# V copied without its bias, and attention scores six quarters behind the maxima

## The chip, the cores and the metric
One NeuronCore of a Trainium2 chip runs the whole program. The metric is the device time of one execution in microseconds (us); lower is better. Engines are named as in the profile: PE (TensorE), DVE (VectorE), ACT (ScalarE), POOL (GpSimd) and SP (SyncE, which here only issues DMAs).

## The reference, cut to what matters
Two pre-norm layers over x of shape (2, 512, 256), all in float32: softmax attention with 16 heads of 16, a routed feed-forward net (8 experts, top 2, and a shared expert), decayed linear attention, and a second routed net (8 experts, top 1).

```python
x = x + _L0_attn_ref(_layernorm(x, axis=-1), Wq, bq, Wk, bk, Wv, bv, Wo, bo)
x = x + _L0_ffn_ref(_layernorm(x, axis=-1), ...)
x = x + _L1_attn_ref(_layernorm(x, axis=-1), ...)
x = x + _L1_ffn_ref(_layernorm(x, axis=-1), ...)
# softmax attention
v = (x @ Wv.T + bv).reshape(B, S, NH, HD).transpose(0, 2, 1, 3)
probs = jax.nn.softmax(scores, axis=-1)
ctx = jnp.einsum('bhqk,bhkd->bhqd', probs, v)
return ctx.transpose(0, 2, 1, 3).reshape(B, S, NH * HD) @ Wo.T + bo
```

Each row of `probs` sums to one, so a bias added to every row of V appears once, unchanged, in `ctx`.

## The kernel before, in words
Every engine runs its own list of instructions in order; semaphores tie them. A PSUM bank has a count of fills and drains: `wait_filled` is a reader's wait for PE, `wait_free` PE's wait for the last reader of the bank's former content. `plan` fixes which bank each product takes, in the order of PE's list.

**The head.** SP loads x, the weights and the biases. DVE and ACT normalise batch 0, PE transposes it (`transposes(0, 0)`, L1495), ACT copies it to XT (L833), and PE projects q and k (`project`, L1525). PE runs `WARM` small bf16 products of the identity before (`keep_warm`, L1544), which nobody reads. Each projection is split into three bf16 parts (ACT L840 and L845, DVE L1090, POOL L698), and `move_part` (L538) has SP send the parts to the rows of QP and KP where attention reads them: 36 DMAs for batch 0 (`move_pair(0, 0)`, `(0, 1)`, `(2)`), then 36 for batch 1 (`move_pair(4, 0)`, `(4, 1)`, `(6)`). A `move_pair` is 12 DMAs of 64 KB for a group of heads, or 12 of 128 KB for `move_pair(2)` and `(6)`.

**Attention.** The work is cut into 8 units u (a batch and 4 heads each), each into 4 quarters. The loop over q (`quarter_of`) interleaves stages with fixed lags. In quarter q, PE computes four products q.k of unit q//4 for the row maxima (`maxima`, L1570), DVE reduces them (L1117). After a unit's last quarter DVE makes three bf16 parts of the negated maxima (L1127 to L1130), PE transposes them one quarter later (L1611), ACT copies them to NMT (L877) and SP sends them to three extra rows of QP (L574). Only then can the unit's scores be made: `LAG` quarters after the maxima, PE computes the transposed scores with the maxima already subtracted (L1605), ACT takes the exponential (L870), and a quarter later PE multiplies by V (L1624). One quarter on come the transposes of the context (L1632) and DVE's division (L1141, L1142), then `ctxT` (ACT L895) and the output product. So with LAG = 7 quarters 0 to 6 hold maxima alone, 7 to 31 both maxima and scores, 32 to 38 scores alone. Maxima and scores alternate head by head where both are there. PE waits for the DMA of NMT at a unit's first score. In quarters 0 and 1 PE also projects V of batch 1, in 2 to 5 q and k of batch 1, and in quarter `LAG - 1`, when nothing of that is there, it runs 28 of the unread products.

**SP in the same loop.** For each unit it waits for NMT and sends it; after the first it also issues `move_pair(4, 0)` and `(4, 1)`, after the second `move_pair(6)`. From quarter `BULK` = 12 it issues one or two pieces a quarter of the next layer's weights (L557, 352 KB each), then of the zeroing of `sorted_x` (L560), each once the scores of that quarter are filled.

**Later stages.** `combine` (L1350) adds the gathered expert rows to x; `take_moments` (L1059) then takes the mean and variance of each tile for layer 1. `plan_linear` names the banks of linear attention. The last net runs 12 tiles (`expert_tiles`, L1766 to L1794); from tile 6 the second half's expert is copied into one of two slots by SP (`copy_expert`, L602), the slots of `ed` (down weights) being freed by `down_products` of the tile two before. The last two tiles' `turn_hidden` (L1753) and `down_products` (L1704) stand after all else.

Of the kernel before, what the change touches and what calls it, by code (L numbers as in the profile page):

```python
# [50 lines left out]
LAG = 7  # L51
# [86 lines left out]
WARM = 36  # L138
# [12 lines left out]
def plan_linear(u):  # L151
# [44 lines left out]
def plan():  # L196
# [70 lines left out]
    for i in range(FOUND, NT1 + 2, 2):  # L267
        for key, lag in (("ex", 0), ("eh", 2), ("eg", 0), ("ed", 2)):
            for j in (i - lag, i - lag + 1):
                if FOUND <= j < NT1:  # L270
                    u.add((key, 1, j))
                    if key == "eg":
                        u.add(("eu", 1, j))
    return u
# [9 lines left out]
def two_layers(nc, d):  # L284
    uses = plan()
    ctx = ExitStack()
    with ctx:
# [22 lines left out]
        def part(region, at, *shape, dt=F32):  # L310
# [9 lines left out]
            elif len(shape) == 3:  # L320
# [12 lines left out]
        bv_row = part(R2, 7424, H)  # L333
# [9 lines left out]
                  "ed": [part(R3, 2048 + 1024 * i, I1 // P, H) for i in range(2)]}  # L343
# [54 lines left out]
        bias_col = sb("bias_col", [P, 4, KT])  # L398
# [39 lines left out]
        copied = {kind: sems(f"copied_{kind}", 2) for kind in ("eg", "eu", "ed")}  # L438
# [69 lines left out]
        def _(sp):  # L508
# [10 lines left out]
            sp.dma_start(bv_row, d["bv0"].partition_broadcast(P)).then_inc(in_rows0, 16)  # L519
# [48 lines left out]
            for q in range(NQ):  # L568
                w = quarter_of(q)
                if "negmax" in w:  # L570
# [31 lines left out]
            def copy_expert(i, kinds):  # L602
# [5 lines left out]
                for kind in kinds:  # L608
                    if i >= 2:
                        wait_filled(sp, (kind, 1, j - 2))  # L610
                    sp.dma_start(copies[kind][i % 2], sources[kind][:, :, bass.ds(copied_expert[i], 1), :])\
                        .then_inc(copied[kind][i % 2], 16)
# [62 lines left out]
        def _(pool):  # L675
# [33 lines left out]
            pool.wait_ge(in_rows0, 32)  # L709
# [97 lines left out]
        def _(act):  # L807
# [38 lines left out]

            norm_sqrt(0, 0)
# [7 lines left out]
            take_xt(0, 1)  # L855
            s.activation(unread[:], eps[:], ACT.Exp)
            for q in range(NQ):
                w = quarter_of(q)
                if "score" in w:
# [166 lines left out]
        def _(dve):  # L1026
# [24 lines left out]
            def take_moments(n, b, keys=(), pr=None, add=False):  # L1051
# [8 lines left out]
                dve.wait_ge(vector_step, k)  # L1060
                for t in norm_at(n, b, pr)[1]:
# [31 lines left out]
            def take_v(b, pr):  # L1093
                bank = wait_filled(dve, ("v", b, pr))
                if (b, pr) == (0, 0):
                    dve.wait_ge(in_rows0, 32)
                    dve.wait_ge(consts, 5)
# [957 lines left out]
```

## Time and profile before
| | |
|---|---|
| median of 3 runs | 446.28 us (443.79 to 447.28) |
| profiled execution, its own time | 448.62 us |
| span of the profiled execution | 446.8 us |
| PE busy | 415.9 us (93%) |
| DVE, ACT, POOL busy | 236.1, 166.4, 88.5 us |
| DMA | 61.05 MB, mean 137 GB/s |

The span runs from the first to the last instruction of the execution. Busy PE includes waits inside a pipelined group of matmuls. The attention stage lies between 24 and 153 us, the first net up to about 280 us, linear attention up to about 346 us, and the second net up to the end.

### The profile page before, as it was taken

The page shows a single profiled execution, that of the slowest core. Times are in us where ns is not written, and L with a number is a line of the kernel's source. Part 1 is how long each engine was busy: PE and PEld are TensorE (multiplying, and loading weights), DVE is VectorE, ACT ScalarE, POOL GpSimd, SP SyncE. Part 2 cuts the span into 40 slices and gives each one's busy share as a digit, 9 for nine tenths or more (in the row PEclk, how much of TensorE's full clock was granted, in tenths as well). Part 3 has the DMA queues.
Part 4 walks back from the last instruction along what each step waited for, and adds up shares of the span by engine and source line. Part 5 has one row for each costly group of instructions (what it writes and reads, how often), then busy time and mean ns, then how long its engine had stood idle before and what let it go on. Part 6 is the DMA issues. An engine that isn't in the chain of part 4 may idle for free.

```text
span 446.8 us, 6998 instructions
## 1 busy us (share of the span) xinstructions
PE 415.9 (93%) x2408; PEld 231.8 (52%) x2408; DVE 236.1 (53%) x545; ACT 166.4 (37%) x345; POOL 88.5 (20%) x101
## 2 busy tenths in 40 slices
PE   7998898999899799999999999899989998999993
PEld 5554222333433474666777756575767674354442
DVE  5389988887682248123232306786578443233331
ACT  2513666667479632103333374233101221211110
POOL 3397100000000001740000027730000051111112
PEclk9999999999999999999999999999999699999998
DMA  6149788543244810537997223281000035886520
GB/s 214 65 109 120 120 115 173 162 133 98 65 138 142 305 51 13 198 118 246 315 313 266 63 85 106 59 320 70 1 1 0 1 125 177 249 252 206 166 93 10
DMA packets 37849, 61.05 MB, mean 137 GB/s; under 512 B 5685, under 2 KB 24887, under 8 KB 37688
## 3 DMA queue, kind: packets, MB, share of 16 engines
q1 hardware_dynamic: 35080, 53.25, 41.6%
q0 software_dynamic: 2736, 7.35, 4.8%
q8 instruction: 21, 0.34, 0.3%
q14 instruction: 12, 0.10, 0.1%
HBM read 39.63 MB, written 15.03 MB: 122 GB/s over the span
## 4 chain that ended last, share of the span: by engine, by line
PE 72%; DVE 14%; DMA 4%; issue 4%; ACT 3%; SPq 2%; POOL 1%; POOLq 0%; DVEq 0%; ACTq 0%
PE ps L1509 29%; PE ps L1704 13%; DVE MX L1117 6%; PE ps L1624 5%; PE ps L1605 3%; PE ps L1834 3%; PE ps L1570 3%; PE ps L1753 2%; DMA R<-NMT 2%; PE ps L1525 2%; PE ps L1495 2%; PE ps L1897 2%; SPq L538 2%; PE ps L1724 2%; PE ps L1920 1%
## 5 line engine op out<-in xcount | busy, mean ns | idle before, releaser
L1117 DVE TENSOR_REDUCE MX<-ps 128x1 f32<-128x512 f32 x128 | 79.6, 683 | 8.1 <-PE ps L1570 8.0
L870 ACT ACTIVATE R<-ps 128x512 f32<-128x512 f32 x128 | 66.7, 603 | 26.2 <-PE ps L1605 26.1
L1704 PE MATMUL ps<-R 128*64 (+2 forms) x364 | 63.9, 482 | 2.6 <-DMA R<-in_ffn 1.2
L766 POOL DMA_INDIRECT sorted_x<-rows_all,slot x24 | 23.6, 981 | 195.7 <-DVE slot L1255 128.0
L1307 DVE TENSOR_TENSOR R<-ps,R 128x176 f32<-128x176 f32 (+1 forms) x35 | 16.2, 462 | 74.5 <-ACT R L940 39.5
L1509 PE MATMUL ps<-R 128*128 x184 | 54.7, 421 | 0.3 <-ACT R L932 0.3
L1570 PE MATMUL ps<-R 96*128 96x512 bf16 x128 | 47.3, 382 | 4.1 <-DVE MX L1117 2.6
L1605 PE MATMUL ps<-R 99*128 99x512 bf16 x128 | 45.4, 380 | 3.8 <-DMA R<-NMT 2.2
L1704 PEld LDWEIGHTS ps<-R 128*64 128x64 f32 x364 | 27.0, 137 | 36.2 <-issue 29.3
L1509 PE MATMUL ps<-XT,R 128*128 128x512 f32 x88 | 38.8, 595 | 0.0
L1509 PEld LDWEIGHTS ps<-R 128*128 128x128 f32 x184 | 31.5, 190 | 7.2 <-issue 1.0
L1624 PE MATMUL ps<-R 128*32 128x512 f32 x256 | 34.1, 604 | 0.6 <-ACT R L870 0.6
L1570 PEld LDWEIGHTS ps<-R 96*128 96x128 bf16 x128 | 12.3, 97 | 38.8 <-DVE MX L1117 17.1
L940 ACT ACTIVATE R<-ps 128x176 f32<-128x176 f32 (+1 forms) x35 | 14.5, 414 | 46.7 <-PE ps L1704 28.6
L775 POOL DMA_INDIRECT R<-sorted_y,slot x16 | 15.5, 968 | 72.0 <-DMA sorted_y<-R 67.5
L932 ACT ACTIVATE R<-ps 128x256 f32<-128x256 f32 x35 | 12.7, 380 | 37.1 <-PE ps L1724 24.9
L1509 PEld LDWEIGHTS ps<-XT,R 128*128 128x128 f32 x88 | 16.5, 190 | 18.8 <-issue 18.7
L800 POOL DMA_INDIRECT out<-R,target x12 | 11.8, 980 | 60.0 <-DVE target L1314 56.0
L1509 PE MATMUL ps<-W,XT 128*128 128x256 f32 x96 | 22.7, 382 | 0.9 <-DVE rows_all L1043 0.9
L1428 DVE TENSOR_TENSOR R<-ps,R 128x2048 f32<-128x2048 f32 x8 | 18.3, 2286 | 8.0 <-PE ps L1897 8.0
L1834 PE MATMUL ps<-R 128*128 128x256 f32 x96 | 21.9, 382 | 0.5 <-DVE R L1364 0.5
L1605 PEld LDWEIGHTS ps<-R 99*128 99x128 bf16 x128 | 12.1, 98 | 18.0 <-issue 5.6
(206 smaller groups left out, 542.9 us busy)
## 6 DMA issues: line engine op xcount, KB each, us to landing
R<-in_ffn SPq DMA_DIRECT2D x26, 512.0 KB, 5.0
R<-in_ffn SPq DMA_DIRECT2D x20, 352.0 KB, 3.2
R<-in_gate SPq DMA_DIRECT2D x1, 4096.0 KB, 14.8
sorted_x<-blank SPq DMA_DIRECT2D x6, 514.0 KB, 5.7
R<-sorted_x SPq DMA_DIRECT2D x24, 128.5 KB, 2.9
R<-R SPq DMA_DIRECT2D x48, 64.0 KB, 2.6
R<-R SPq DMA_DIRECT2D x24, 128.0 KB, 6.0
sorted_x<-blank SPq DMA_DIRECT2D x12, 256.0 KB, 2.1
```

The lines of the kernel that those rows point to most:

```text
L766: g.indirect_dma_start(sorted_x[n], bass.IndirectOffsetOnAxis(ap=slot[:, k, t:t + 1], axis=0), rows_all[:, t, 0:(H, ROW)[n]], None).then_i ...
L775: g.indirect_dma_start(bufs0[6][:, i, :], None, sorted_y, bass.IndirectOffsetOnAxis(ap=slot[:, k, t:t + 1], axis=0))\
L870: s.activation(PT[:, i % NPT, :], ps[:, bank, :], ACT.Exp, scale=1.0 / HD ** 0.5)\
L1117: v.reduce_max(MX[:, u, h, qt:qt + 1], ps[:, bank, :], AX.X).then_inc(drained[bank], 1)
L1307: v.tensor_tensor(hh[:, j % 2, 0:hw], up, sg[:, j % 2, 0:hw], ALU.mult).then_inc(drained[bank], 1)
L1428: v.tensor_tensor(PD[:, n % 2, :], ps[:, 0:SCORE_BANKS, :].rearrange("p k i -> p (k i)"), DT.rearrange("p h i -> p (h i)"), ALU.mult).then ...
L1509: ins = t_.matmul(out, lhsT, rhs, start=n == 0, stop=n == len(pairs) - 1, **kw)
L1570: t_.matmul(ps[:, bank, :], QP[b][0:KR, 4 * g + h, tok(qt)], KP[b][0:KR, 4 * g + h, :], start=True, stop=True).then_inc(filled[bank], 1)
L1605: t_.matmul(ps[:, bank, :], KP[b][0:KR + 3, 4 * g + h, tok(kt)], QP[b][0:KR + 3, 4 * g + h, :], start=True, stop=True).then_inc(filled[ban ...
L1624: ins = t_.matmul(ps[32 * h:32 * h + 32, 6, :], VA[:, TB * b + kt, col:col + 32], PT[:, (16 * u + 4 * kt + h) % NPT, :], start=kt == 0, st ...
L1704: ins = t_.matmul(out[SUB * c:SUB * c + SUB, :], lhsT[:, P * k + SUB * c:P * k + SUB * c + SUB], ws[c][:, k], start=k == 0, stop=k == w.sh ...
L1834: ins = t_.matmul(ps[:, bank, H * e:H * e + H], HS[:, m, tok(t)], sd0[:, m, :], start=m == 0, stop=m == MS - 1)
```

## The change
`LAG` goes from 7 to 6. V is copied by ACT without a bias, in place of DVE's addition; its bias is added once by ACT as it copies the transposed context (`ctxT`), and the broadcast load of the bias row is dropped. `WARM` goes from 36 to 40, and five more unread products follow each of the two groups of `transposes(0, 0)`. `move_pair(4, 1)` goes behind the second NMT and `move_pair(6)` behind the third. The 28 unread products stood in quarter `LAG - 1`, which is now quarter 5; that quarter holds a projection, and the `elif` leaves them out. Linear attention's banks are permuted. `combine` takes each tile's statistics as soon as the tile is added. In the second net the down weights get a third slot (half of XT), and the last two tiles' `turn_hidden` come between and behind the products of the two tiles before.

```diff
-LAG = 7
+LAG = 6
-WARM = 36
+WARM = 40
...
     for m in range(KT):
-        u.add(("k1", 0, m), 2 + m)
+        u.add(("k1", 0, m), 4 + m)
     for m in range(KT):
-        u.add(("q1", 0, m), 4 + m)
+        u.add(("q1", 0, m), 6 + m)
     for pr in range(2):
-        u.add(("v1", 0, pr), 6 + pr)
+        u.add(("v1", 0, pr), 2 + pr)
...
     for pr in range(2):
-        u.add(("kt", 0, pr), 6 + pr)
+        u.add(("kt", 0, pr), 4 + pr)
...
-            sp.dma_start(bv_row, d["bv0"].partition_broadcast(P)).then_inc(in_rows0, 16)
...
                     if u == 0:
                         move_pair(4, 0)
+                    if u == 1:
                         move_pair(4, 1)
-                    if u == 1:
+                    if u == 2:
                         move_pair(6)
...
-                    if i >= 2:
-                        wait_filled(sp, (kind, 1, j - 2))
+                    n = len(copies[kind])
+                    if i >= n:
+                        wait_filled(sp, (kind, 1, j - n))
...
+            def take_v(b, pr):
+                bank = wait_filled(act, ("v", b, pr))
...
+                s.activation(VA[:, t:t + 2, 0:NH * (HD + 1)].rearrange("p t (h e) -> p t h e", h=NH)[:, :, :, 0:HD],
+                             ps[:, bank, :].rearrange("p (t h e) -> p t h e", t=2, h=NH), ACT.Copy)\
+                    .then_inc(drained[bank], 1)
...
-                        s.activation(XT[:, kt, S * b:S * b + S], ps[:, bank, :], ACT.Copy).then_inc(drained[bank], 1)
+                        s.activation(XT[:, kt, S * b:S * b + S], ps[:, bank, :], ACT.Identity,
+                                     bias=bias_col[:, 4, kt:kt + 1]).then_inc(drained[bank], 1)
...
+                    if k:
+                        dve.wait_ge(added, i + 1)
+                        done = step(v.bn_stats(stats[:, t, :], X[:, t, :]))
...
                     ins.then_inc(filled[bank], 1)
+                    if dummies:
+                        keep_warm(("qk", 0), dummies)
...
-            transposes(0, 0)
+            transposes(0, 0, 5)
...
                             for j in (i - 2, i - 1):
                                 down_products(j)
+                                if i == nt - 2:
+                                    turn_hidden(j + 2)
+                    for j in (nt - 2, nt - 1):
+                        down_products(j)
```

DVE's `take_hidden` of the last two tiles and the bank plan move in the same way.

## Rows read from the trace of the kernel before

**Rows 1.** The page: shares of the chain that ended last, and a group (busy, mean ns).

```profile
PE 72%; DVE 14%; DMA 4%; issue 4%; ACT 3%; SPq 2%; POOL 1%; POOLq 0%; DVEq 0%; ACTq 0%
L1117 DVE TENSOR_REDUCE MX<-ps 128x1 f32<-128x512 f32 x128 | 79.6, 683 | 8.1 <-PE ps L1570 8.0
```

**Rows 2.** Timeline (start, length, engine, line, idle before), the head.

```profile
9.65 9.29 PE L1525 MATMUL ps<-XT,W 128*128 128x512 f32 x16 [0.73 <-issue]
...
13.19 0.34 PEld L1525 LDWEIGHTS ps<-XT,W 128*128 128x128 f32 x1 [0.52 <-issue]
13.50 0.69 ACT L840 ACTIVATE R<-ps,bias_col 128x512 bf16<-128x512 f32 x1 [3.54 <-PE ps L1525]
14.05 0.20 PEld L1525 LDWEIGHTS ps<-XT,W 128*128 128x128 f32 x1 [0.52 <-issue]
...
14.21 23.73 SPq L538 DMA_DIRECT2D R<-R  x36
...
14.49 0.19 PEld L1525 LDWEIGHTS ps<-XT,W 128*128 128x128 f32 x1 [0.24 <-issue]
```

**Rows 3.** Timeline, the quarters before the first score.

```profile
26.94 0.68 DVE L1099 TENSOR_TENSOR R<-ps,R 128x512 f32<-128x512 f32 x1
...
39.42 0.89 SPq L574 DMA_DIRECT2D R<-NMT  x1
...
40.36 16.24 SPq L538 DMA_DIRECT2D R<-R  x24
...
42.18 0.94 PE L1544 MATMUL ps<-identity_bf 128*128 128x128 bf16 x14
...
46.17 0.38 PE L1605 MATMUL ps<-R 99*128 99x512 bf16 x1 [1.07 <-issue]
```

**Rows 4.** The chain of waits (start, length, what), units 1 and 2.

```profile
56.65 2.28 DMA R<-NMT
...
65.59 7.12 DMA R<-NMT
```

**Rows 5.** Timeline of SP's queue, the issues of `move_pair(6)`.

```profile
57.45 8.10 SPq L538 DMA_DIRECT2D R<-R  x12
```

**Rows 6.** DMA rates, 66 to 76 us in 40 equal slices.

```profile
GB/s 111 98 217 127 94 102 143 160 119 102 160 164 115 127 152 147 129 137 184 156 104 129 227 293 237 349 406 417 372 406 383 439 192 68 23 0 0 79 135 124
```

**Rows 7.** Waits of 14 to 150 us: total, times, longest.

```profile
PE ps L1605 <- DMA R<-NMT: 2.2, 2, 1.2
```

**Rows 8.** Timeline of PE, the first maximum of two quarters in a row.

```profile
54.73 0.39 PE L1570 MATMUL ps<-R 96*128 96x512 bf16 x1
...
57.58 0.39 PE L1570 MATMUL ps<-R 96*128 96x512 bf16 x1
```

**Rows 9.** The chain of waits: a unit apart, and a quarter apart in the tail.

```profile
77.56 0.99 PE ps L1624 x8
...
90.11 0.99 PE ps L1624 x8
...
138.67 0.99 PE ps L1624 x8
...
140.63 1.00 PE ps L1624 x8
```

**Rows 10.** Windows of PE: length, busy, granted clock, DMA share, GB/s.

```profile
69.30:72.70 3.40, 2.24 (x14) 1.00 1.08 195
348.60:355.40 6.80, 6.80 (x28) 0.50 0.01 2
```

**Rows 11.** Timeline, the start of linear attention.

```profile
284.93 6.12 DVE L1350 SCALAR_TENSOR_TENSOR rows_all<-R,weight,rows_all 128x256 f32<-128x256 f32 x8
285.04 7.11 PE L1509 MATMUL ps<-XT,W 128*128 128x512 f32 x16 [1.06 <-DVE rows_all L1376]
```

**Rows 12.** The end: the chain of waits.

```profile
432.49 3.57 DMA R<-in_ffn
```

**Rows 13.** The end: timeline of PE.

```profile
433.97 1.09 PE L1753 MATMUL ps<-identity,R 128*128 128x128 f32 x8
...
436.31 3.67 PE L1704 MATMUL ps<-R 128*64 x32 [1.25 <-DMA R<-in_ffn]
```

More of the change, by code:

```diff
@@ L266, in plan @@
         u.add((key, 1, i))
-    for i in range(FOUND, NT1 + 2, 2):
+    for i in range(FOUND, NT1, 2):
         for key, lag in (("ex", 0), ("eh", 2), ("eg", 0), ("ed", 2)):
@@ L273, in plan @@
                         u.add(("eu", 1, j))
+                    if key == "ed" and i == NT1 - 2:
+                        u.add(("eh", 1, j + 2))
+    for j in (NT1 - 2, NT1 - 1):
+        u.add(("ed", 1, j))
     return u
@@ L342, in two_layers @@
                   "eu": [part(R3, 1024 * i, KT, I1) for i in range(2)],
-                  "ed": [part(R3, 2048 + 1024 * i, I1 // P, H) for i in range(2)]}
+                  "ed": [part(R3, 2048 + 1024 * i, I1 // P, H) for i in range(2)]
+                  + [XT[:, 0, :].rearrange("p (k h) -> p k h", k=I1 // P)]}
         gu0 = part(R4, 0, KT, E, GU0)
@@ L437, in two_layers @@
         zeroed = sems("zeroed", 2)
-        copied = {kind: sems(f"copied_{kind}", 2) for kind in ("eg", "eu", "ed")}
+        copied = {kind: sems(f"copied_{kind}", n) for kind, n in (("eg", 2), ("eu", 2), ("ed", 3))}
         consts = sem("consts")
@@ L855, in _ @@
             take_xt(0, 1)
+            for pr in range(2):
+                take_v(0, pr)
             s.activation(unread[:], eps[:], ACT.Exp)
@@ L858, in _ @@
                 w = quarter_of(q)
+                if "v" in w:
+                    take_v(*w["v"])
                 if "score" in w:
@@ L1108, in _ @@
                 remainder(i)
-            for pr in range(2):
-                take_v(0, pr)
             for q in range(NQ):
@@ L1331, in expert_tiles @@
                     finish(j)
-                for i in range(FOUND, nt + 2, 2):
+                for i in range(FOUND, nt, 2):
                     if i > FOUND:
@@ L1335, in expert_tiles @@
                             take_hidden(j)
-                    if i < nt:
-                        for j in (i, i + 1):
-                            multiply(j)
+                    for j in (i, i + 1):
+                        multiply(j)
                     if i > FOUND:
@@ L1487, in _, with transposes @@
             t_ = nc.tensor
-            def transposes(n, b):
+            def transposes(n, b, dummies=0):
                 for kt in range(KT):
@@ L1693, in half_weights @@
                         else:
-                            out.append(copies[kind][i % 2])
+                            out.append(copies[kind][i % len(copies[kind])])
                     return out
@@ L1708, in wait_copied @@
                 def wait_copied(kind, i):
-                    pe.wait_ge(copied[kind][i % 2], 16 * (i // 2 + 1))
+                    n = len(copies[kind])
+                    pe.wait_ge(copied[kind][i % n], 16 * (i // n + 1))
                 def turn_rows(i):
@@ L1793, in expert_tiles @@
                                 down_products(j)
+                                if i == nt - 2:
+                                    turn_hidden(j + 2)
+                    for j in (nt - 2, nt - 1):
+                        down_products(j)
                     return
```

53 lines of the change are left out of this document (22 added, 31 removed).

## The prediction
> **What bounds the kernel now.** I read the page first, for the chain that ended last: PE holds 72% of it, DVE 14%, DMA 4% and SP's issuing 2% [rows 1]. So PE sets the pace nearly everywhere, and a gain must shorten PE's own work, a wait of PE, or its time at the low clock. The timeline of the head comes next. The weight loads of the first projections start 0.86 us apart (13.19 to 14.05), the next 0.44 us apart (14.05 to 14.49) [rows 2]: with the same work per step, PE ran at half its rate, 1.2 GHz, up to 14.05. At 14.21 SP starts 36 DMAs back to back, 23.73 us long [rows 2]. Behind them in its queue stands the first NMT, issued at 39.42, and PE's first score starts at 46.17 [rows 3]. Third, the chain of waits through units 1 and 2 is the transport of NMT twice: once issued late and 2.28 us under way, once 7.12 us under way [rows 4]. Fourth, the steady attention: a quarter with maxima and scores takes 57.58 - 54.73 = 2.85 us [rows 8], a unit 90.11 - 77.56 = 12.55, and a quarter of the tail 140.63 - 138.67 = 1.96 [rows 9]. Last the end, where PE waits for a weight copy [rows 12, 13].
>
> **The head.** The five products behind the first group of transposes stand ahead of the second group. Fourteen such products take 0.94 us at full rate [rows 3], 0.067 each, so five cost 0.3 us, and about 0.6 at half rate. The second five fall into PE's 0.73 us of idle time before the projections [rows 2] and cost nothing; if that gap were gone they would cost another 0.3. What they may buy: the first projection is four steps, 0.86 - 0.44 = 0.42 us each slower than later ones, 1.7 us in all. PE idled and stuttered between the 36 old products and 9.65, and the clock rose only 4.4 us after the projections began; with four products more before and ten in the gaps I expect it up by 10 us. I take -1.4. The ends are +0.6 (it does not rise earlier) and -1.9 (the fifth slow step is on the path too). This gain is passed on whole: SP's 36 issues start at the first part and have no gap in them.
>
> **V on ACT, and the first score.** DVE loses four additions of 0.68 us [rows 3]. With them gone, the lead is one quarter shorter as well, but none of this starts the first score sooner. It waits for the first NMT, which was 46.17 - 39.42 = 6.75 us from issue to use [rows 3] because it lies in SP's queue behind `move_pair(2)`, whose data start at 14.21 in a fixed chain. So the first score moves by the head's -1.4 alone, to about 44.8. PE will reach it in quarter 6 at about 40 (two additions and 1.4 us earlier than 41.7) and stand still for some 4.5 us; the products that filled quarter 6 are gone. What is gained is that DVE is then done with its arrears. The first three scored quarters took 54.73 - 46.17 = 8.56 us [rows 3, 8], with DVE still reducing old maxima in the first; PE's own work there is a light quarter (eight steps of 0.22, no V) and two of 2.85, 7.5 with the transposition. I take 8.0, so -0.6; ends 0 and -1.0. The dropped load frees an issue on SP before 14 us, where SP waits anyway: nothing.
>
> **The queue of SP.** PE's two waits for NMT are 2.2 us together [rows 7]. The second NMT was issued only when 24 moves, 16.24 us of SP's time, were through [rows 3]; with 12 ahead (about 8.1 us, begun near 38) it goes out when it is ready. The third has 64 KB moves ahead that are issued at the pace at which they land. Both waits go: -2.2. What is late next is the fourth. Let t be the transposition of the third unit's maxima. NMT goes out at t + 0.65, `move_pair(6)` starts at t + 1.6. It held the DMA engines from 57.45 [rows 5] until the NMT behind it landed at 65.59 + 7.12 = 72.71 [rows 4], 15.3 us, so to t + 16.9. SP then already has the four weight pieces of quarters 12 to 15 behind it, at about 400 GB/s [rows 6] 0.9 us each: t + 20.5. Only behind those lies the fourth NMT. PE wants it two quarters after its transposition, at t + 12.55 + 4.3 = t + 16.9. The wait is +3.6, taken as +3.5; ends 0 and +4.6 (the moves slower by 1, as when others are ahead). The second batch's moves themselves are needed ten quarters later and wait nobody out. Later units had no wait in the trace, and lose a quarter of slack, of which two were there: nothing.
>
> A sentence on the pages: the Trainium skill, "DMA: Bandwidth & Descriptors", section "Queues, rings and completion order", has each DMA engine take its ring in order but says that completion is not first-in first-out for a whole issuing queue; by that a short DMA could overtake, the fourth wait would be 0 and the time that of rival B below. The trace bears the other reading out so far, with 7.12 us behind moves against 2.28.
>
> **One full quarter more.** As the first score is anchored, the shorter lag turns one tail quarter into a full one: 2.85 - 1.96 = +0.9 [rows 8, 9]. If the anchor were not there, a lead quarter of about 3 us would go too; the end is -2.
>
> **Steady units.** Four quarters of 2.85 and about 0.8 us of transposes are 12.2; the unit takes 12.55. The rest is DVE holding back a maximum's bank, once after making NMT and once after the division. Now both lie in the same quarter, behind PE's V products: I take half of it over four units, -0.6. Ends -1.5, and +1.5 should DVE, 683 ns a maximum [rows 1], fall behind in one lump.
>
> **Small edits.** The context copies with a bias may each take some hundredths more than without (0.69 us with a bias [rows 2]), two of four on the path: +0.1, ends 0 and +0.3. `combine` with statistics woven in does the same work with four more waits a batch; it was not held by gathers in batch 1, 6.12 us of adding [rows 11]: +0.1, ends -0.5 and +0.4. Linear attention's first projection no longer waits 1.06 us for DVE [rows 11], as bank 4 has long been free; but its states now wait for DVE's decay of q, which frees their new banks, and this gives most of it back: -0.2, ends -1.1 and +0.3.
>
> **The end.** The last down copy goes out at 432.49, after the product that frees its slot, and takes 3.57 us [rows 12]. With three slots it goes a tile earlier, some 10 us before use. PE's hidden transposes take 1.09 from 433.97, and its next product starts at 436.31 [rows 13]: 2.34 us become about 1.0, as the hidden copies of DVE go beside products. -1.4, ends -1.5 and -0.9.
>
> **Sum.** -1.4 - 0.6 - 2.2 + 3.5 + 0.9 - 0.6 + 0.1 + 0.1 - 0.2 - 1.4 = -1.8 us. The profiled execution took 448.62 us (span 446.8), so it would take 446.8. It lies 2.3 above the median of the three runs, inside what runs differ by; the same step from the median 446.28 gives **444.5 us**. A measurement of this kernel tells about 1% from no change, 4.5 us.
>
> **Rivals.** The forecast has 0.40.
> A, slower: the clock. PE stands still for some 4.5 us before the first score and 3.5 before the fourth unit's. The trace holds a stretch of 6.8 us at half rate [rows 10], and waits of PE of up to 1.2 us that did not bring it down [rows 7, 10]; the new ones are three times as long and lose the filling products. A fall of that length costs PE-bound work half of it, 3.4 us. One gives 447.9, slower than before; both 451.3. It decides once either wait is followed by steps of 0.43 us where 0.22 is usual. Against it: half of quarter 6 is bound by DVE. 0.25, of which both 0.09.
> A sentence on the pages: the Trainium skill, "TensorE: Matmul & The Clock Gate", section "Why this matters for your kernels", warns that idle gaps between bursts of matmuls bring PE back to half rate; by that this rival would be the likeliest, and rows 10 show that such a fall happens in this kernel.
> B, the moves and pieces are through in time, the fourth NMT not waited for: -1.8 - 3.5 = -5.3, 441.0. For it: a move pair alone could go faster than one queued behind another. 0.22.
> C, the change does not do what it adds at the head: the clock rises no sooner, +0.6 instead of -1.4: about +0.2, 446.5. For it: the old 36 products did not raise it either. 0.13.
>
> **Range and chances.** 440.0 to 450.0 holds the forecast with its small ends, C, most of B and one fall; it leaves out both falls and the far end of B. Faster than 441.8: most of B (0.16) and the forecast's low end (0.10), 0.26. Slower than 450.7: both falls (0.09) and 0.02 of the rest, 0.11. Within 1%: 0.63.
>
> **What would show it.** Load spacing of 0.43 us from 10 us on; SP's first move near 12.8; the first score near 44.8 with some 4.5 us of idle PE before it; waits of L1605 for NMT at unit 3 and at no other after the first; granted clock 1.00 from 40 to 100 us; the last `move_pair(6)` data 15 us after its first issue; no DMA wait at the end, and about 1.4 us less between the last pair's transposes and the product behind. The prediction is wrong if the first score comes long before 44 us, if the clock falls, or if unit 3 does not wait.

## The result, and the profile of the changed kernel

The changed kernel takes **451.65 us** in the median of four runs (450.56 to 453.93), the kernel before 446.07 beside it: ratio 1.0139, 95% interval 1.0106 to 1.0172. It is slower by 1.4%, where 444.5 us and a range of 440.0 to 450.0 had been forecast. It was timed once more with six runs: 451.92 us, 1.0164 [1.0121, 1.0208]. So the loss is real. Of all executions told of here one, of the kernel called p6_split below, fell in the slower of two states, and its ratios and comparisons leave it out. The profiled execution took 451.06 us (span 448.3), 0.6 below the median. The profiled one of before stood 2.3 above the median of its three; the two spans are therefore only 1.5 us apart, and the places at which the time moves matter more here than the end.

The page of the changed kernel (its parts 1, 2, 4 and 5). Lines moved by the edit: a maximum's product was L1570 and is L1585, a score's L1605 and is L1620, the reduction L1117 and is L1126.

```profile
span 448.3 us, 6969 instructions
PE 414.3 (92%) x2394; PEld 229.9 (51%) x2394; DVE 235.0 (52%) x541; ACT 169.7 (38%) x349; POOL 88.8 (20%) x101
...
PEclk9999799899999999999999999899999999999998
...
PE 70%; DVE 16%; issue 5%; ACT 4%; DMA 3%; POOLq 0%; POOL 0%; DVEq 0%; ACTq 0%
...
L1126 DVE TENSOR_REDUCE MX<-ps 128x1 f32<-128x512 f32 x128 | 80.4, 684 | 22.6 <-PE ps L1585 22.4
...
L1620 PE MATMUL ps<-R 99*128 99x512 bf16 x128 | 48.1, 398 | 8.8 <-DMA R<-NMT 4.6
```

PE had 72% of the chain and has 70%. PEclk, in tenths for 40 slices of 11.2 us, dips at the fifth and eighth slice (near 45 and 87 us) and once near 285. The scores now have 8.8 us of idle time ahead of them, 4.6 of it ended by NMT; [rows 7] showed 2.2 for the same line.

**The head.** Timeline of the weight loads and of SP's first move (start, length, engine, line, idle before):

```profile
9.73 0.19 PEld L1540 LDWEIGHTS ps<-XT,W 128*128 128x128 f32 x1 [0.24 <-issue]
10.16 0.19 PEld L1540 LDWEIGHTS ps<-XT,W 128*128 128x128 f32 x1 [0.24 <-issue]
...
11.99 0.70 SPq L541 DMA_DIRECT2D R<-R  x1
```

The loads are 0.43 us apart from the first projection on, where they were 0.86 apart up to 14.05 [rows 2]: full rate, 2.4 GHz, from the start. SP's moves begin 2.2 us earlier than in [rows 2]. That is measured against an execution of before whose head was slow; b_queue and b_lag6_queue below have the head of before and send their first move at 11.85 and 11.92 us.

**The first score.** It moved from 46.17 [rows 3] to 43.78, and PE stands still ahead of it (timeline of PE):

```profile
43.78 0.59 PE L1620 MATMUL ps<-R 99*128 99x512 bf16 x1 [3.93 <-issue]
```

Windows of PE in the same trace (length, busy, granted clock, DMA share, GB/s):

```profile
39.80:43.80 4.00, 0.07 (x2) 0.86 1.17 123
42.50:49.50 7.00, 5.72 (x14) 0.51 0.77 95
83.20:86.20 3.00, 0.00 (x0) 1.00 1.03 358
86.90:90.40 3.50, 3.50 (x13) 0.52 0.47 145
284.90:288.30 3.40, 3.40 (x11) 0.52 0.37 112
```

Behind the wait the granted clock is 0.51, the lower of TensorE's two levels (1.2 GHz), up to about 49.4. Such a stretch is called a half-rate stretch below. Before, no stretch of attention was at half rate. By the second full quarter the 2.4 us gained are down to 0.8 (53.92 against 54.73 in [rows 8]).

**Unit 3.** Timeline of SP's queue there (start, length, engine, line, number of issues):

```profile
66.07 0.75 SPq L577 DMA_DIRECT2D R<-NMT  x1
66.86 7.76 SPq L541 DMA_DIRECT2D R<-R  x12
74.67 2.10 SPq L560 DMA_DIRECT2D R<-in_ffn  x4
78.49 0.79 SPq L577 DMA_DIRECT2D R<-NMT  x1
```

And the chain of waits (start, length, what):

```profile
78.21 0.27 ACT NMT L895
78.48 0.02 issue
78.49 7.70 DMA R<-NMT
86.19 0.05 issue
86.24 0.39 PE ps L1620
```

SP is not the hold-up: it issues the NMT 0.02 us after ACT has written it. The 7.70 us pass behind that, while the DMA engines move other work, 358 GB/s in the window of 83.2 to 86.2. PE idles for 4.23 us, does a few products at full rate, and then runs at half rate for 3.4 us: products start 0.42 apart instead of 0.22. From this first score to unit 2's transposes it takes 7.07 us (86.24 to 93.31); in a_late below, which has no half-rate stretch there, 5.48 (82.74 to 88.22). So the stretch costs 1.6 us. The same stretch in the timeline of PE:

```profile
86.24 0.39 PE L1620 MATMUL ps<-R 99*128 99x512 bf16 x1 [4.23 <-DMA R<-NMT]
...
87.61 0.63 PE L1585 MATMUL ps<-R 96*128 96x512 bf16 x1
88.03 0.63 PE L1620 MATMUL ps<-R 99*128 99x512 bf16 x1
```

Units 1 and 2 don't wait any more. Attention ends 3.2 us later than before, by the last unit's transposes (150.58 in the kernel before; timeline of PE):

```profile
153.81 0.63 PE L1647 MATMUL ps<-identity,R 128*128 128x128 f32 x4 [0.80 <-ACT R L906]
```

The end is then 1.0 us shorter, with no wait for a copy between the last pairs' transposes (timeline; [rows 13] had 2.34 us from the transposes to the next product, here it is 0.59 and 0.58):

```profile
434.79 0.66 PE L1769 MATMUL ps<-identity,R 128*128 128x128 f32 x4
435.38 1.95 PE L1719 MATMUL ps<-R 128*64 x16
437.26 0.66 PE L1769 MATMUL ps<-identity,R 128*128 128x128 f32 x4
437.84 2.38 PE L1719 MATMUL ps<-R 128*64 x20
```

### The profile page after: what moved, and what is told of

It is laid out like the page before. It is cut to its first block, busy times and chain, and to the rows that moved or that the text cites. A ratio compares the mean times of both kernels' runs of the same rounds, so it can differ in the third digit from the quotient of the medians.

```text
span 448.3 us, 6969 instructions
## 1 busy us (share of the span) xinstructions
PE 414.3 (92%) x2394; PEld 229.9 (51%) x2394; DVE 235.0 (52%) x541; ACT 169.7 (38%) x349; POOL 88.8 (20%) x101
## 4 chain that ended last, share of the span: by engine, by line
PE 70%; DVE 16%; issue 5%; ACT 4%; DMA 3%; POOLq 0%; POOL 0%; DVEq 0%; ACTq 0%
PE ps L1524 26%; PE ps L1719 14%; DVE MX L1126 6%; PE ps L1639 5%; PE ps L1585 5%; PE ps L1620 4%; PE ps L1852 3%; PE ps L1769 2%; DMA R<-NMT 2%; PE ps L1540 2%; DVE rows_all L1360 2%; PE ps L1740 2%; PE ps L1915 1%; PE ps L1508 1%; PE ps L1938 1%
## 5 line engine op out<-in xcount | busy, mean ns | idle before, releaser
L1126 DVE TENSOR_REDUCE MX<-ps 128x1 f32<-128x512 f32 x128 | 80.4, 684 | 22.6 <-PE ps L1585 22.4
L1620 PE MATMUL ps<-R 99*128 99x512 bf16 x128 | 48.1, 398 | 8.8 <-DMA R<-NMT 4.6
L1585 PE MATMUL ps<-R 96*128 96x512 bf16 x128 | 49.1, 397 | 3.8 <-DVE MX L1126 2.1
L1639 PE MATMUL ps<-R 128*32 128x512 f32 x256 | 35.0, 619 | 0.6 <-ACT R L888 0.6
L1585 PEld LDWEIGHTS ps<-R 96*128 96x128 bf16 x128 | 12.7, 100 | 37.9 <-issue 20.3
L1620 PEld LDWEIGHTS ps<-R 99*128 99x128 bf16 x128 | 12.7, 101 | 24.2 <-issue 9.0
L1852 PE MATMUL ps<-R 128*128 128x256 f32 x96 | 23.6, 404 | 0.4 <-DVE R L1378 0.4
```

Of the source, the lines that this page charges most:

```text
L1126: v.reduce_max(MX[:, u, h, qt:qt + 1], ps[:, bank, :], AX.X).then_inc(drained[bank], 1)
L1585: t_.matmul(ps[:, bank, :], QP[b][0:KR, 4 * g + h, tok(qt)], KP[b][0:KR, 4 * g + h, :], start=True, stop=True).then_inc(filled[bank], 1)
L1620: t_.matmul(ps[:, bank, :], KP[b][0:KR + 3, 4 * g + h, tok(kt)], QP[b][0:KR + 3, 4 * g + h, :], start=True, stop=True).then_inc(filled[ban ...
L1639: ins = t_.matmul(ps[32 * h:32 * h + 32, 6, :], VA[:, TB * b + kt, col:col + 32], PT[:, (16 * u + 4 * kt + h) % NPT, :], start=kt == 0, st ...
L1852: ins = t_.matmul(ps[:, bank, H * e:H * e + H], HS[:, m, tok(t)], sd0[:, m, :], start=m == 0, stop=m == MS - 1)
```

## The experiments

**Theory:** the loss is in the two waits for NMT that the shorter lag makes, at the first score and at unit 3, and in the half-rate stretches behind them. **Rivals:** V on ACT, the woven statistics or the banks cost it; or SP's place in the queue does. All ratios are to the kernel before timed beside each run. Names with `a_` and `after` are the changed kernel, with one thing altered; `b_` is the kernel before with one part of the change, or two; `l7_` and `p7_` are the changed kernel at lag seven; `p6_` and `p7_` have the moves spread, and `nw` is without the woven statistics. The runs, with the half-rate stretches of each profiled execution (start and length in us, without the one at the very end):

| run | median us (runs) | ratio [95%] | half-rate stretches |
|---|---|---|---|
| a_lag7 | 444.10 (4) | 0.9941 [0.9919, 0.9964] | 46.0: 3.4 |
| a_lag7_again | 446.23 (12) | 1.0010 [0.9979, 1.0041] | none |
| b_lag6 | 446.91 (12) | 1.0028 [0.9997, 1.0058] | 9.2: 3.4; 43.3: 6.8; 166.2: 3.4 |
| b_queue | 443.93 (12) | 0.9965 [0.9940, 0.9991] | 44.4: 3.4; 163.9: 3.4 |
| b_lag6_queue | 451.14 (6) | 1.0143 [1.0106, 1.0180] | 42.5: 6.8; 86.9: 3.4 |
| after_again | 451.92 (6) | 1.0164 [1.0121, 1.0208] | 42.7: 6.8; 87.1: 3.4; 285.1: 3.4 |
| a_late | 445.91 (10) | 0.9973 [0.9946, 1.0000] | 43.1: 6.8 |
| a_oldqueue | 447.66 (10) | 1.0009 [0.9975, 1.0044] | 42.7: 6.8; 165.6, 281.7, 353.3: 3.4 each |
| a_actq | 452.57 (4) | 1.0169 [1.0108, 1.0230] | 41.8: 6.8; 86.2: 6.8; 287.6: 3.4 |
| a_fill | 449.51 (10) | 1.0073 [1.0041, 1.0106] | 168.0, 284.1, 355.8: 3.4 each |
| p6_split | 447.59 (10) | 1.0022 [0.9983, 1.0061] | 67.4: 6.8; 166.3, 282.4, 354.1: 3.4 each |
| p6_split_nw | 444.61 (10) | 0.9981 [0.9953, 1.0009] | 68.0: 6.8 |
| p7_split | 444.89 (10) | 1.0004 [0.9971, 1.0036] | none |
| l7_noweave | 443.89 (10) | 0.9966 [0.9929, 1.0002] | 43.6: 6.8 |
| l7_dvev | 445.77 (10) | 1.0001 [0.9960, 1.0041] | 163.5, 279.6, 351.3: 3.4 each |
| l7_late | 445.34 (12) | 0.9983 [0.9950, 1.0016] | 46.0, 278.1, 349.8: 3.4 each |
| b_head | 445.44 (10) | 1.0005 [0.9966, 1.0044] | 166.0, 282.0, 353.7: 3.4 each |
| b_tail | 444.80 (10) | 0.9996 [0.9967, 1.0025] | 8.7, 165.7: 3.4 each |

### Which part costs it

**Everything but the lag.** Changed kernel with

```diff
-LAG = 6
+LAG = 7
```

> The changed kernel with LAG = 7 again, all else as changed (the 28 unread products stand in quarter 6 again). Theory W (waits for NMT and the low clock behind them): unit 3's wait, 4.2 us in the changed kernel, shrinks by a quarter of 2.85 to about 1.4 and no fall of the clock follows it; the first score waits 1 to 2 us with the unread products ahead, no fall there either. About 5 us less than the changed kernel: 446 to 447. Rival S (the steady part, the statistics in combine and the banks cost the time): only the one full quarter comes back, 0.9 us: 450.7.

444.1 us: the loss is gone, and the wait of unit 3 is 0.62 us. So the lag is needed for the loss. The same kernel timed again, with twelve runs, follows.

> The changed kernel with the lag of seven quarters once more, on another chip placement than its first timing (444.1, four runs, ratio 0.994), because the kernels near it scattered between 443.9 and 445.8. If the gain of 0.6% is real, the ratio's interval here again lies below 1 (443.5 to 445). Rival, that its four runs were lucky ones: 445 to 446.5, an interval that holds 1.

446.2: the rival held. Four runs that lay within 1.3 us of each other had given an interval that the twelve don't meet. The 0.6% of the first timing is not shown as a gain; what stands is "no loss at lag seven".

**The lag alone.** Kernel before with LAG = 6.

> The kernel before with the score lag cut from seven quarters to six and nothing else. My theory now: the lag costs through PE's waits for NMT. With SP's queue in the order of before (all 24 moves of units 0 and 1's batch ahead of the second NMT), PE reaches the first score earlier than its NMT (wait 3 to 5 us, the score itself where it was, near 46.2), units 1 and 2 wait more than the 2.2 us of before (one quarter less of slack, about 1 to 2 us more), unit 3 does not wait, and a tail quarter becomes a full one, +0.9. With DVE still taking V, the lead quarter that goes is partly DVE's. Together +2 to +4 us, 448 to 450, with a stretch of half rate behind the first wait. Rival, that the lag alone is free and only the new queue order with it costs: within 1 us of before, 445.5 to 447.

446.9, only 1.0 us above before, less than my +2 to +4, and nearer to the rival. Its waits are as I had put them: the first score has its long one, and a half-rate stretch behind it. Timeline of PE, then the chain:

```profile
45.55 0.58 PE L1605 MATMUL ps<-R 99*128 99x512 bf16 x1 [4.20 <-issue]
...
71.94 0.39 PE L1605 MATMUL ps<-R 99*128 99x512 bf16 x1 [1.05 <-DMA R<-NMT]
```

```profile
67.38 4.52 DMA R<-NMT
```

Unit 3 has no wait at all, and the waits of units 1 and 2 shrink from 2.2 us to 1.4. So 4.2 us of standing still and 6.8 us of half rate at the first score cost nearly nothing by themselves: the score waits for its NMT in either kernel, and what PE does ahead of it was slack. The likely reason for the rest is that part of the slow stretch falls where DVE and the NMTs of units 1 and 2 had set the pace before; no run tests it alone.

**The queue alone, and both.** The kernel before with

```diff
                     if u == 0:
                         move_pair(4, 0)
+                    if u == 1:
                         move_pair(4, 1)
-                    if u == 1:
+                    if u == 2:
                         move_pair(6)
```

> The kernel before (lag seven) with the changed order of SP's queue and nothing else. The 2.2 us of waits at units 1 and 2 go, at unit 3 a wait of 0.5 to 1 us comes, no half-rate stretch by them: 444 to 445.5, a ratio of 0.996 to 0.999. Rival, that the waits removed come back elsewhere (the head of the next unit is held by DVE's maxima): 445.5 to 446.5.

443.9 us, 0.9965 [0.994, 0.9991]: the waits of units 1 and 2 are gone as forecast, and beside a_lag7's first four runs it is the one kernel of the study that is faster than before with an interval clear of 1. As the best of many, and with an upper end of 0.9991, it is a weak gain.

> The kernel before with lag six and the changed order of SP's queue (12 moves ahead of the second NMT, 12 ahead of the third, the second batch's 12 ahead of the fourth), nothing else. Lag six alone gave 446.9 (1.003). If the fourth NMT behind the second batch's moves is what turns the shorter lag into a loss: no wait at units 1 and 2, one of 3 to 5 us at unit 3, 448 to 450. Rival, that lag and queue together cost no more than the lag, and the loss of the changed kernel needs the V copies and the head as well (PE earlier at every wait): 446 to 447.5.

451.1 us, 1.0143: with two edits, the lag and the queue, the loss of the whole change is there. Alone they are worth +1.0 and -1.8 us, together +5.4; the difference, 6.3 us, belongs to the two together. One row of each shows where. The first of unit 3's scores in b_queue, and in b_lag6_queue (timeline of PE):

```profile
82.23 0.39 PE L1606 MATMUL ps<-R 99*128 99x512 bf16 x1 [0.55 <-DMA R<-NMT]
```

```profile
86.39 0.39 PE L1606 MATMUL ps<-R 99*128 99x512 bf16 x1 [4.35 <-DMA R<-NMT]
```

The chain of waits has the NMT under way for about the same time in b_queue and in b_lag6_queue:

```profile
74.56 7.62 DMA R<-NMT
```

```profile
78.52 7.82 DMA R<-NMT
```

Both kernels start their first score at the same time (44.10 and 44.04 us), yet the NMT of unit 3 goes out 4.0 us later at lag six. What the lag takes away is the quarter in which those 7.6 us were hidden: a wait of 0.55 becomes 4.35, and the half-rate stretch at 86.9 comes only behind the long one. That is 3.8 us and some 1.6, most of the 6.3. The last unit's transposes move by -3.1 in b_queue and +3.3 in b_lag6_queue against 150.9 before, and by -0.3 in b_lag6; of these four the kernel before and b_lag6 had the slow head, so b_queue and b_lag6_queue compare best with each other. The group of these transposes, in that order of kernels (ns: least, median, most; first and last start):

```profile
L1633 PE MATMUL ps<-identity,R x32: 272/273/329, 62.3 to 147.8; 128*128 128x128 f32 x32
```

```profile
L1633 PE MATMUL ps<-identity,R x32: 272/273/329, 62.5 to 154.2; 128*128 128x128 f32 x32
```

```profile
L1632 PE MATMUL ps<-identity,R x32: 272/273/329, 63.8 to 150.6; 128*128 128x128 f32 x32
```

The changed kernel itself once more, timed beside these two:

> The changed kernel timed once more, beside the next two. Its first ratio, 1.014, rests on four runs, and the changed kernel with lag seven gave 0.994 with four runs and 1.001 with twelve. If the loss is real in its whole size: 450.5 to 452.5, and the waits for NMT at the first score and at unit 3 again 3.5 to 4.5 us. Rival, that four runs were unlucky by the scatter of the half-rate stretches, some 1.7 us each: 448 to 450, still slower than before by 0.5 to 1%.

451.9: as before, and 0.8 from b_lag6_queue with intervals that overlap. Its waits are 4.96 and 4.22 us. V on ACT, the banks, the head, the woven statistics (the weave) and the end add, all together, nothing that these timings can tell. That is a sum and not five zeros: the end gives 1.0 us back, while the mean granted clock of the six executions is 0.975 against 0.984 in b_lag6_queue.

### What the wait at unit 3 is made of

**The weight pieces.** The changed kernel with

```diff
-BULK = 12
+BULK = 17
```

> The changed kernel with the first weight piece in quarter 17 instead of 12 (BULK), so that the fourth NMT stands behind move_pair(6) alone. Theory W: unit 3's wait falls from 4.2 by four pieces of 0.9 us to about 0.6, and the half-rate stretch behind it (1.8 us) goes: about 5 us less, 446.5. Rival S: no change, 451.6. If the moves alone hold it: wait of 3 us or more left.

445.9 us: 5.7 us of the loss go, with lag six and the new queue kept. The NMT is under way for half as long, and the wait is 0.21 us (chain of waits, then timeline of PE):

```profile
79.02 3.68 DMA R<-NMT
```

```profile
82.74 0.39 PE L1620 MATMUL ps<-R 99*128 99x512 bf16 x1 [0.21 <-DMA R<-NMT]
```

The twelve moves stand ahead of the NMT as they did; four weight pieces don't. So of the 7.7 us, 4.0 are those pieces, the last work sent ahead of it. The wait at the first score and the stretch at 43.1 are still there and the kernel is not slower than before: a second sign, with b_lag6, that the first wait is cheap, though a weaker one, as this kernel also has the waits of units 1 and 2 removed and the shorter end.

**The queue's place.** The NMT sent from ACT, which no move or weight piece goes through:

```diff
+                    wait_drained(act, ("nm", u))
+                    b, g = divmod(u, 4)
+                    act.dma_start(QP[b][KR:KR + 3, 4 * g:4 * g + 4, :].rearrange("a h (q t) -> a (h q) t", t=P),
+                                  NMT[:, u % 2, :]).then_inc(negmax_loaded[u], 16)
...
                     wait_drained(sp, ("nm", u))
-                    b, g = divmod(u, 4)
-                    sp.dma_start(QP[b][KR:KR + 3, 4 * g:4 * g + 4, :].rearrange("a h (q t) -> a (h q) t", t=P),
-                                 NMT[:, u % 2, :]).then_inc(negmax_loaded[u], 16)
```

> The changed kernel (LAG 6), but NMT is sent by ACT, right behind ACT's copy, and not by SP. It then does not stand in SP's queue behind the moves and the weights. Theory W, with the place in SP's queue as cause: each NMT lands in 2.5 to 4 us, the first score starts near 41 instead of 43.8, unit 3 waits 0 to 1 us, no fall of the clock: 441 to 444. Rival D (the DMA engines are full, whoever issues): NMT still takes about 6 us in both places, 449 to 452. Sending costs ACT about 0.75 us eight times, of which it has idle time for most.

452.6 us, no better. Unit 3 (timeline):

```profile
79.61 0.73 ACTq L896 DMA_DIRECT2D R<-NMT  x1
...
86.60 0.61 PE L1621 MATMUL ps<-R 99*128 99x512 bf16 x1 [3.47 <-DMA R<-NMT]
```

6.94 us from its issue to its landing, against 7.70 from SP's. My theory of the queue's place fell: what holds the NMT back holds it whichever queue it comes by. The DMA view shows where the time goes. Per queue it gives packets, MB and their share of the 16 engines; q1 is SP's, q10 ACT's. From 79.6 to 83.9 us, then from 83.9 to 86:

```profile
q1 hardware_dynamic: 548, 1.35, 103.3%
```

```profile
q1 hardware_dynamic: 317, 0.78, 98.7%
q10 hardware_dynamic: 51, 0.01, 2.7%
```

For 4.3 us none of the NMT's packets moves, and then it shares the engines with SP's for two more. Whether the first part is spent in the engines or in what feeds them, the trace does not tell. The Trainium skill, "DMA: Bandwidth & Descriptors", section "Queues, rings and completion order", has SP and ACT own a ring each on every DMA engine and the engine take turns between the rings; by the turns alone the small NMT would be through far ahead of the moves and pieces. The trace bears it out only from 83.9 on, where both queues move, and not in the 4.3 us before; in all it is 0.8 us sooner of 7.7.

**The old order at lag six.**

> The changed kernel with SP's old order: both halves of move_pair(4) behind the first NMT, move_pair(6) behind the second; LAG stays 6. Theory W: unit 3 no longer waits, but units 1 and 2 do, each by its old wait of 1.0 to 1.2 us plus the lost quarter of 2.85, so 4 us twice, with falls of the clock: 451 to 455. Rival S: SP's order matters little, 451 to 452.

447.7 us, far below both my 451 to 455 and the rival's 451: unit 3 has no wait, and the waits of units 1 and 2 come back, but with 1.0 us together (0.67 at unit 2) and not with 4 each. Why the lost quarter does not show there is not answered by a run of its own. Against the changed kernel it is 4 us faster, which is the same reading from the other side: order and lag cost only together.

**Filling the wait.** Fifteen products of 512 columns that nobody reads, ahead of the first scores of units 0 and 3, so that PE does not stand still:

```diff
                     if kt == 0:
+                        if u in (0, 3):
+                            keep_warm(("s", u, 0, 0), 15, 4)
                         pe.wait_ge(negmax_loaded[u], 16)
```

> The changed kernel with 15 unread products of 512 columns ahead of PE's wait at the first score of units 0 and 3, so that PE is busy while NMT is on its way; the waits stay as they are. Theory W: the granted clock stays 1.00 from 40 to 100 us; what the two half-rate stretches cost comes back, 1.8 us at unit 3 and 0 to 1.5 at the first score: 448.5 to 450. Rival S: no change or slower by what the products overrun, 451.6 to 452.5.

449.5 us. No half-rate stretch is left between 40 and 100 us, and 2.1 of the 5.6 us are gone. So the two stretches behind the waits are about a third of the loss, if the products themselves cost nothing.

They are not all of the clock's part. The granted clock of every execution is on record: its mean is 0.976 over the ten of the changed kernel and 0.993 over the 127 of the kernel before. As an estimate, 2 x (1 - clock) x span, that is 21.6 us at half rate against 6.4; in a_fill it is 11.4. The changed kernel thus has about 5 us of half rate more than the two stretches explain. Within one kernel, executions with 1 us more of half rate are 0.36 us longer (132 executions of the kernels with the new head, each against its own kernel's mean). By that the extra 15 us would be worth about 5 us, most of the loss. This is an estimate from a correlation, and the stretch at the first score is cheaper in b_lag6, so the clock's share lies somewhere between a third and most. The other terms leave room for it: the wait at unit 3 and the full quarter cost 5.1 us, the waits that are gone and the shorter end give 3.2 back.

**Spreading the moves.** `move_pair(2)` with its last six moves behind the first NMT, and `move_pair(6)` with its first six behind the second:

```diff
-            move_pair(2)
+            move_pair(2, 0, slice(0, 2))
...
                     if u == 0:
+                        move_pair(2, 0, slice(2, 6))
                         move_pair(4, 0)
                     if u == 1:
                         move_pair(4, 1)
+                        move_pair(6, 0, slice(0, 2))
                     if u == 2:
-                        move_pair(6)
+                        move_pair(6, 0, slice(2, 6))
```

> The changed kernel (LAG 6, NMT on SP) with the moves cut so that fewer bytes are outstanding when NMT goes out: the last 6 of the 12 DMAs of move_pair(2) come behind the first NMT, and the first 6 of move_pair(6) already behind the second NMT. Theory D (the backlog of bytes in the DMA engines at the time NMT is issued sets its landing, whoever issues it): the first NMT lands 3 to 5 us earlier, near 40, the fourth about 5 us earlier, so both waits fall below 1.5 us and no half-rate stretch follows: 441 to 444. Rival: the later moves are then late themselves and PE waits for them at unit 2; 447 or more.

447.6 us, where I had 441 to 444; the rival's number held, though it had the moves and not the NMT late. The waits at the first score and at unit 3 are gone, and a new one of 3.35 us for NMT stands at unit 2, where eighteen moves now lie ahead of it, with the half-rate stretch at 67.4 close by. Timeline of SP:

```profile
50.46 12.72 SPq L541 DMA_DIRECT2D R<-R  x18
63.22 0.75 SPq L577 DMA_DIRECT2D R<-NMT  x1
```

The backlog was moved, not taken away.

> The same cut of the moves with LAG 7. Theory D with the price of a full quarter: all waits are gone in both, so LAG 7 gains less: against the run with LAG 7 and uncut moves (444.1) it gains the first score's wait, 1 to 2 us: 442.5. If LAG 6 is worth having once nothing waits, p6_split is 0.5 to 2 us below this one; if not, above.

444.9 at lag seven, where I had 442.5: within the noise of b_queue and a_lag7_again, so no gain from the spread moves.

### The other parts

> The kernel before with the head's change alone (WARM 40 and five unread products behind each group of the first transposes). Forecast's step: PE is at full rate when the projections start, and the first score moves 1.4 to 2.4 us forward with all behind it: 444. Rival: with LAG 7 the later waits for NMT take it back: 446.

The rival's 446 is nearer. The first score comes at 43.6, but the waits of units 1 and 2 grow from 1.01 and 1.22 to 2.15 and 1.48: of 2.5 us gained, 1.0 arrive at the end of attention, and the median is that of before (445.4). All 15 profiled executions with this part had the projections at full rate from the start. Of the five without it three were slow there (before; b_lag6 to 12.6 us; b_tail to 12.1) and two were not (b_queue, b_lag6_queue). Loads in the timeline of b_queue, with the head of before:

```profile
9.59 0.19 PEld L1526 LDWEIGHTS ps<-XT,W 128*128 128x128 f32 x1 [0.24 <-issue]
10.02 0.19 PEld L1526 LDWEIGHTS ps<-XT,W 128*128 128x128 f32 x1 [0.24 <-issue]
```

So the part seems to make steady what otherwise happens in some executions; five executions without it are few.

> The kernel before with the last net's part alone (third slot for down weights, the last two tiles' order). Forecast's step: 1.0 to 1.4 us less at the end, 444.9; no DMA wait before the last products.

The kernel before with the three slots and the new order at the end: 444.8, a ratio of 0.9996 [0.9967, 1.0025]. From the last product of linear attention's states to the last down product it takes 100.3 us, against 101.3 in b_queue, b_lag6 and b_lag6_queue: 1.0 us in the profile, below what the timing resolves.

> The changed kernel with LAG 7 and with the statistics taken behind combine as before. Theory: weaving them in made the stretch from the first addition to the transposes 0.36 us longer (7.39 against 7.03), so this one is 0.4 us below the run with LAG 7 alone (444.1), and PE's wait there falls from 1.5 to 1.1. Rival: the weave is what brings the clock down near 285 us, then up to 2 us less in the mean.

Lag seven with the statistics behind `combine` again: 443.9 us, 0.9966 [0.9929, 1.0002], with lag seven and the weave 444.1 and 446.2. And lag six with the split moves:

> p6_split with the statistics taken behind combine as before. The pair with and without the weave on LAG 7 gave 444.1 and 443.9. Expected 0.4 us below p6_split, up to 2 if it spares the half-rate stretch near 285 us.

444.6 against 447.6 with the weave. The intervals against the kernel before overlap ([0.9953, 1.0009] and [0.9983, 1.0061]), but the two were timed side by side, and compared directly their means are 2.4 us apart (95% interval 0.9 to 3.8). The estimate of time at half rate is 10.5 us without the weave and 15.1 with it. So with the spread moves the weave costs some 2 us; at 0.36 us for each us of half rate, 1.6 of it would be the clock's. At lag seven the estimate is 7.9 us without the weave and 8.2 and 11.1 with it, from different timings, and decides nothing.

> The changed kernel with LAG 7 and V back on DVE with its bias (the context copied without one). Forecast's step: V on ACT gives nothing, as the first score waits for its NMT anyway, and the bias in the context copy costs 0.1: 444.0, within 0.5 of the run with V on ACT. Rival: DVE's lead counts, 1 to 2 us more, 445.5.

V back on DVE at lag seven: 445.8, the rival's number, but between the two timings of V on ACT. Nothing to tell.

> The changed kernel with the lag of seven quarters and the bulk of the weight pieces sent from quarter 17 on instead of 12. If the pieces ahead of unit 3's NMT are what is left of the waits at lag 7 (0.6 us there), this takes at most 0.6 us off: 443.5 to 444.3, no wait for NMT at unit 3, and every chunk's weights still in time. Rival, that the pieces then come in the way of the later moves or come late for their products: 445 or more, with a wait for weights behind quarter 30.

The weight pieces later at lag seven: 445.3, above what I expected and the same within the noise. Where unit 3's wait is 0.5 to 0.6 us, there is little for them to give.

## Why the prediction was wrong

The forecast's sum (-1.8 us) came to +5.6. By its own steps:

- **The step that failed: the clock.** The sum has no term for it. The text gave a fall behind long waits to rival A, at 0.25, and 0.09 for both. Both came, in both profiled executions of the changed kernel and in that of b_lag6_queue. Rival A's number for both, 451.3, is close to the measured 451.65, but that is luck: it stood on a sum with other steps wrong and priced both falls alike. Its condition, steps of 0.43 us where 0.22 is usual, is what the timeline at 87.6 us shows. "Against it: half of quarter 6 is bound by DVE" did not protect PE: it had 0.07 us of work in 4.00.
- Rival A had 3.4 us for each fall. The stretch at the first score did cost the changed kernel time (10.14 us to 53.92, where 8.0 had been taken), but b_lag6 has it too and loses about 1 us in all. The stretch at unit 3 is 3.4 us long, not 6.8, and costs 1.6. a_fill, without both, gets 2.1 us back. By the granted clocks there are about 5 us more at half rate in other places, which no rival had.
- **The head: right only where the old head was slow.** -1.4 was forecast, -2.2 came at SP's first move and -2.4 at the first score, against the profiled execution of before. Where the old head happened to run at full rate (b_queue, b_lag6_queue) there is nothing to gain, and b_head's ratio is 1.0005. "Passed on whole" was wrong too: in b_head the NMT waits behind take 1.4 of it.
- **The first score's wait: right.** About 4.5 us of idle PE, measured 3.93, 4.96, and 4.24 in b_lag6_queue.
- **The arrears of DVE: missed,** hidden under the half-rate stretch: the first scored quarters took 1.6 us more than before, where -0.6 was expected.
- **The waits of units 1 and 2: right,** -2.2. b_queue shows what they are worth alone, -1.8.
- **The fourth NMT: right in place, a little small.** +3.5 forecast, 4.23 measured, with 7.70 us from issue to landing where the working gave 7.3 (t + 13.2 to t + 20.5). In a_late `move_pair(6)` with the NMT behind it takes 15.3 us (67.39 to 82.70), as the working had it. Its pieces were taken at 0.9 us each and measure 1.0 (a_late: 4.0 for four).
- **A full quarter more: right.** +0.9 forecast; 9.45 us against 8.45 from unit 5's transposes to unit 6's, and +1.0 for the lag alone.
- **Steady units: missed.** -0.6 forecast; from unit 2's transposes to unit 5's it is 44.10 us against 44.15.
- **Small edits: the weave was sized too small.** +0.1 was forecast; `combine(0)` to its transposes takes 7.39 us against 7.03, and PE's wait behind it 1.50 against 1.13. With half-rate stretches counted, the pair p6_split and p6_split_nw puts it at 2.4.
- **Linear attention: no gain found,** 56.1 us from the transposes to the last product of the states in a_late against 56.0 before; and in both profiled executions of the changed kernel a half-rate stretch at 285 behind that wait, which makes it 57.5, and for which the sum had nothing.
- **The end: right, a little large.** -1.4 forecast, -1.0 measured.

In the profiled executions the three places under half-rate stretches (+2.2 at the first scored quarters, 1.6 at unit 3, 1.4 at 285) are 5.2 of the 7.4 us between forecast and result.

A sentence on the pages: the Trainium skill, "TensorE: Matmul & The Clock Gate", section "Why this matters for your kernels", warns of idle gaps between bursts of products, and the trace agrees for the two waits of 3.93 and 4.23 us.

What stays open: half-rate stretches near 164 to 168, 278 to 288 and 350 to 356 us come and go between executions, often two or three in one. Near 278 to 288 they stood in eight of the twelve profiled kernels with the weave (the changed kernel and a_lag7 each counted twice) and in one of eight without. With the direct comparison of p6_split and p6_split_nw that makes the weave's longer wait the likely cause near 280, but not a certain one: a_late, p7_split and both of a_lag7 have the weave and not the stretch. What brings the stretches near 165 and 352 is open.

## What to carry to other kernels

Price a shorter software pipeline by the longest transfer that it must still hide, not by the work it saves: the lag and the queue order were worth +1.0 and -1.8 us alone, and +5.4 together, since each used the quarter of slack that the other needed. Where a small transfer gates an engine, count every byte the DMA engines hold at its issue, weight prefetch included, since neither the queue it goes by nor a prompt issue helps; holding back a prefetch is the cheapest cure (5.7 us here, which only brought the kernel back to the level of before). And judge a wait of several microseconds of PE as a wait and a clock fall together, one that costs only where PE sets the pace behind it.

## What was unexpected of the hardware

- The NMT, small as it is, took 7.70 us from issue to landing behind the backlog by SP's queue and 6.94 by ACT's; with four weight pieces fewer ahead it took 3.68.
- Waits of PE of 3.3 to 5.6 us had half rate behind them in each case (3.35, 3.39, 3.47, 3.93, 4.14, 4.20, 4.22, 4.23, 4.24, 4.35, 4.96, 5.44, 5.56), for 3.4 or 6.8 us; in attention those up to 1.3 had none. In between it went both ways: 1.41 in b_queue, 1.90 in l7_noweave, 2.20 in a_lag7 and 2.24 in l7_late, all at the first score, had a stretch of 3.4, 6.8, 3.4 and 3.4 us behind them; 1.71 in a_fill and 1.90 in a_lag7_again at the same place, 1.48 and 2.15 at the later units of b_head, and 2.13 in the lead of a_late had none.
- The stretches come in two lengths only, 3.4 and 6.8 us, away from the very end, and the time at half rate goes with most of the scatter between executions of one kernel (correlation 0.90 over the 132 named above). The 29 timings of the kernel before taken beside b_lag6 lie between 443.2 and 448.8; for a change of half a per cent ten or twelve runs were needed, and four misled (0.9941 for a kernel that gave 1.0010).
